# Value copies, attention on half of them, and other orders in the second group and the last two groups

## The chip, the cores and the metric

One Trainium2 chip, eight cores, each with two of the sixteen sequences and all weights. The time is that of the slowest core, in device microseconds, median over runs. No data passes between cores.

## The reference

Per sequence of 1024 tokens with 256 features: a layer norm, linear attention with 16 heads of 16 and features elu + 1, causal, a residual, a second layer norm, and a channel mix with a token shift, a squared relu and a sigmoid gate, with a residual.

```python
x = x + attn(layernorm(x), W_q, W_k, W_v, W_o)
x = x + ffn(layernorm(x), W_r, W_k, W_v, mu_r, mu_k)
# attn: phi = elu(.) + 1; S, z = sums over the chunks before
y = (phi_q @ S + tril(phi_q @ phi_k.T) @ v) / clip(phi_q @ z + rowsum, 1e-6)
# ffn, with x_prev the token before
r = sigmoid((mu_r * x + (1 - mu_r) * x_prev) @ W_r)
k = (mu_k * x + (1 - mu_k) * x_prev) @ W_k
out = r * (relu(k) ** 2 @ W_v)
```

## The kernel before

Each core walks through 8 macros of 256 tokens, two tiles of 128 each; four macros make a sequence. A chunk is 32 tokens, four to a tile. Every engine has its own program, written out by hand, and they meet at counting semaphores. The loop `for i in range(2, MACROS)` is a software pipeline, here called a group: in group i TensorE projects macro i to queries, keys and values, does the attention and output projection of macro i-1, and the channel mix of macro i-2. Most matrix products are split in high and low halves, so each needs a rounded copy (`..._hi`, by ScalarE) and a rest (`..._lo`, by VectorE). LAST is macro 7; the last two macros have functions of their own after the loop (`..._last`), that work tile by tile.

TensorE (lines 1432 to 1460) goes in this order in a group: `queries(i)`, `attend(i-1, 0)`, `keys(i)`, `ffn_keys(i-2)`, `attend(i-1, 1)`, `values(i)`, `turn_y(i-1)`, `ffn_gate(i-2)`, `turn_keys(i)`, `project_out(i-1)`, `scores(i, 0)`, `state_products(i, 0)`, `turn_x(i+1)`, `ffn_values(i-2)`, `scores(i, 1)`, `turn_x2(i-1)`, `state_products(i, 1)`. In the second group (i = 2) the second attention and `turn_y` stand ahead of `values`.

The values. ScalarE writes each macro's values from PSUM in two forms: `values_for_state` (L515), four copies, and `values_for_pairs` (L522), sixteen copies of 32 partitions, one per chunk and slot. Each adds one to `v_ready`; COPIES is 20. `attend(m, t)` has two parts: 32 small matmuls of the masked scores with the values (L1246), the first half of them with chunks 0 and 1, the second with 2 and 3, and 16 with the state (L1258). For t = 0 it waits for all copies of its macro:

```python
if t == 0:
    pe.wait_ge(v_ready, COPIES * (m + 1))
```

ScalarE's order at the end of a group (lines 666 to 679): `half_sigmoid`, the four copies of chunk 0, `round_x(i+1)` (L474, waits for `turn_x`), `copy_sums`, the copies of chunks 1 and 2, `keep_x2T(i-1)` (L540, waits for `turn_x2`), the copies of chunk 3, `round_xk(i-1)`.

The normalisation. `normalise(m, t)` on VectorE (L837 to L843) divides the attention's sums; `turn_y(m)` on TensorE waits for both tiles of it. In the second group `rest_xr(0)` (L909) stands before `normalise(1, 1)`. GpSimd's `parity_q(i)` (L364, writes q_par) waits for `rest_xr`, and its `rstd(i+1)` (L357) stands behind it; VectorE's `normal1(i+1)` waits for that. VectorE's `feature_map` for keys (L805, phi_k) reads two tensors in SBUF.

The end. TensorE runs `turn_x2_last(0)` and `(1)`, which wait for the two tiles' normalised x2, then the value product of macro 6 (L1472, `whole_by_token`), then `ffn_keys_last` of both tiles, `ffn_gate_last` of both, `ffn_values_last` of both. VectorE does, per tile, `time_shift_last` (L972) and `mix_last` for keys, then `gate(6)` (L926), then `mix_last` for the gate of both tiles (L982), `residual(6)`, and `gate_last` of both. ScalarE does `keep_x2T_last` (L602) and `relu_square_last` of both tiles, then `half_sigmoid_last` of both; the first of these waits for `gate(6)`. SyncE stores macro 6 after `residual(6)`, then the last macro tile by tile.

Of the kernel before, what the change touches and what calls it, by code (L numbers as in the profile page):

```python
# [44 lines left out]
def build(nc, x, w_q, w_k, w_v, w_o, f_r, f_k, f_v, mu_r, mu_k, out):  # L45
# [10 lines left out]
    with ctx:  # L56
# [110 lines left out]
        def tokens(b):  # L167

            return b.rearrange("p (t n) -> p t n", t=TILES)
# [278 lines left out]
        def _(act):  # L448
# [20 lines left out]
            def round_x(m):  # L469

                act.wait_ge(pe_xT, m + 1)
                if m >= 1:
                    act.wait_ge(pe_v, m)
                a.activation(xT_hi[:, :], ps_xT, ACT.Copy).then_inc(xT_hi_ready, 1)  # L474
# [39 lines left out]
                    rows = slice(0, (c + 1) * CHUNK)  # L514
                    a.activation(v_state[rows, m % 2, :, c, :, 0:DH], heads[rows], ACT.Copy).then_inc(v_ready, 1)  # L515

            def values_for_pairs(m, chunks):

                pairs = ps_v.rearrange("p t (b s r d) -> p (t b) s r d", s=SLOTS, r=2, d=DH)
                for c in chunks:  # L520
                    for slot in range(SLOTS):
                        a.activation(  # L522
                            v_pair[key_rows(slot, c), m % 2, c].rearrange(
                                "p t b r s w -> p (t b) r s w")[:, :, :, slot, 0:DH],
                            pairs[c * CHUNK:(c + 1) * CHUNK, :, slot], ACT.Copy).then_inc(v_ready, 1)
# [126 lines left out]
            for i in range(2, MACROS):  # L652
                if i >= 3:
                    copy_sums(TILES * i - 1)
                raw(i, ps_q, q_relu, q_exp, pe_q, phi_q_ready, q_raw_ready)
                if i == 2:
                    round_xk(0)
                raw(i, ps_k, k_relu, k_exp, pe_k, phi_k_ready, k_raw_ready)
                round_xr(i - 2)
                relu_keys(i - 2)  # L660
                square(i - 2)
                round_act(i - 2)
                round_y(i - 1)
                values_for_state(i)
                keys_by_token(i)
                half_sigmoid(i - 2)
                values_for_pairs(i, (0,))
                if i + 1 < MACROS:
                    round_x(i + 1)
                    copy_sums(TILES * i)  # L670
                    values_for_pairs(i, (1, 2))
                else:
                    copy_sums(TILES * i)
                    values_for_pairs(i, (1, 2, 3))
                keep_x2T(i - 1)
                if i < LAST:
                    values_for_pairs(i, (3,))
                if i <= SPLIT:
                    round_xk(i - 1)
# [6 lines left out]
                keep_x2T_last(t)  # L686
            for t in range(TILES):
                relu_square_last(t)
            for t in range(TILES):
                half_sigmoid_last(t)  # L690

        @block.vector
        def _(dve):
# [105 lines left out]
            def feature_map(m, exp, relu, phi, raw_done, readers, signal):  # L799

                dve.wait_ge(raw_done, 2 * (m + 1))
                if m >= 1:
                    for reader in readers:
                        dve.wait_ge(reader, m)
                v.scalar_tensor_tensor(out=phi[:, :], in0=exp[:, :], scalar=1.0, in1=relu[:, :],  # L805
                                       op0=ALU.min, op1=ALU.add).then_inc(signal, 1)
# [97 lines left out]
            def rest_xr(m):  # L904

                dve.wait_ge(xr_hi_ready, m + 1)
                if m >= 1:
                    dve.wait_ge(pe_r, m)
                v.tensor_tensor(xr_lo[:, :], xr[:, :], xr_hi[:, :].bitcast(F32),  # L909
                                ALU.subtract).then_inc(xr_lo_ready, 1)  # L910
# [57 lines left out]
            def time_shift_last(t):  # L968

                b = LAST % 2  # L970
                dve.wait_ge(x2T_ready, 2 * (LAST + 1) + t)
                v.tensor_tensor(shift[:, :, t * P:(t + 1) * P], x2T[:, b, :, 1 + t * P:1 + (t + 1) * P],  # L972
                                x2T[:, b, :, t * P:(t + 1) * P], ALU.subtract).then_inc(shift_ready, 1)
# [63 lines left out]
            for i in range(2, MACROS):  # L1037
                normalise(i - 1, 0)
                if i == 2:
                    rest_xk(0)  # L1040
                    f_low(1)
                mix(i - 2, mu_r_sb, xr, xr_hi_ready, xr_ready)
                feature_map(i, q_exp, q_relu, phi_q, q_raw_ready, (q_par_ready,), phi_q_ready)
                rest_xr(i - 2)
                normalise(i - 1, 1)
                if i + 1 < MACROS:
                    statistics1(i + 1)
                feature_map(i, k_exp, k_relu, phi_k, k_raw_ready, (pe_ktok,), phi_k_ready)
                rest_y(i - 1)
                if i + 1 < MACROS:  # L1050
                    normal1(i + 1)
                if i == 2:
                    f_high(2)
                    f_low(2)
                rest_act(i - 2)
                if i >= 3:
                    residual(i - 3)
                residual1(i - 1)
                statistics2(i - 1)
                mask_scores(i, 0)  # L1060
                if i + 1 < MACROS:
                    rest_x(i + 1)
                normal2(i - 1)
                mask_scores(i, 1)
                gate(i - 2)
                if i == LAST:
                    run_last_state()
                time_shift(i - 1)
                if i == LAST:
                    normalise(LAST, 0)  # L1070
                mix(i - 1, mu_k_sb, xk, xk_hi_ready, xk_ready)
                if i <= SPLIT:
                    rest_xk(i - 1)
# [6 lines left out]
            residual1_last(1)  # L1080
            normal2_last(0)
            normal2_last(1)
            for t in range(TILES):
                time_shift_last(t)
                mix_last(t, mu_k_sb, xk, pe_fk, xk_ready)
            gate(LAST - 1)
            for t in range(TILES):
                mix_last(t, mu_r_sb, xr, pe_r, xr_ready)
            residual(LAST - 1)
            for t in range(TILES):  # L1090
                gate_last(t)
# [2 lines left out]
        def _(pe):  # L1094
# [133 lines left out]
            def attend(m, t):  # L1228

                n = TILES * m + t  # L1230
                pe.wait_ge(probs_ready, n + 1)
                if t == 0:
                    pe.wait_ge(v_ready, COPIES * (m + 1))
                    if m >= 1:
                        pe.wait_ge(x2_ready, m)
                elif m < LAST:
                    pe.wait_ge(yn_ready, n)
                else:
                    pe.wait_ge(state_ready, n + 1)
                for half in range(2):  # L1240
                    for blk in range(KB):
                        for low in range(2):
                            for par in range(2):
                                c, g = 2 * half + low, half * PAIRS + SLOTS * blk
                                rows = slice((2 * low + par) * CHUNK, (2 * low + par + 1) * CHUNK)
                                mm(ps_y[n][rows, g:g + SLOTS], probs[:, t, c % 2, c // 2, blk, par],  # L1246
                                   v_pair[:, m % 2, c, t, blk, par],
                                   start=half == 0 and blk == 0, stop=False, skip_group_check=True)
                pe.wait_ge(state_ready, n + 1)
                for half in range(2):  # L1250
                    for blk in range(KB):
                        for low in range(2):
                            c, g = 2 * half + low, half * PAIRS + SLOTS * blk
                            if c == 0 and n % SEQ_TILES == 0:
                                continue
                            prefix = state[:, (n - 1) % STATES, blk, CHUNKS - 1] if c == 0 else \
                                state[:, n % STATES, blk, c - 1]
                            last = mm(ps_y[n][2 * low * CHUNK:2 * (low + 1) * CHUNK, g:g + SLOTS],  # L1258
                                      q_par[:, m % 2, blk, t * CHUNKS + c].rearrange("p r q -> p (r q)"),
                                      prefix, start=False, stop=True, skip_group_check=True)  # L1260
                last.then_inc(pe_y, 1)
# [205 lines left out]
            project_out_last(1)  # L1467
            ffn_gate(LAST - 1)
            turn_x2_last(0)
            turn_x2_last(1)  # L1470
            pe.wait_ge(act_k_ready, LAST)
            whole_by_token(tokens(bank_y[:, :]), f_t[:, FV - FR], act_k).then_inc(pe_fo, 1)  # L1472
            for t in range(TILES):
                ffn_keys_last(t)
            for t in range(TILES):
                ffn_gate_last(t)
            for t in range(TILES):
                ffn_values_last(t)
# [25 lines left out]
```

## Time and profile before

| what | us |
|---|---|
| median of 3 runs | 169.78 |
| lowest and highest | 169.41, 169.95 |
| the profiled execution | 169.68 |
| its span (slowest core) | 168.0 |

A row of the timeline is one instruction or a run of equal ones: its start in us from the span's start, the time from the first start to the last end, engine, line, operation, output and inputs, and the count. What stands in square brackets is how long that engine was idle before it, and what ended the wait. PE is the matmul track of TensorE, PEld its weight loads, DVE is VectorE, ACT ScalarE, POOL GpSimd. Instructions of one engine overlap a little in their recorded times, as they are pipelined. In the chain, "issue" is time in which the engine waited for nothing that the profile names.

### The profile page before, as it was taken

The numbers are of one execution on the slowest core, as the hardware profiler recorded it, in microseconds if no ns is written. First come the engines' busy times: TensorE is split into PE (matmuls) and PEld (weight loads), VectorE is DVE, ScalarE is ACT, GpSimd is POOL, SyncE is SP. The second block draws the span as 40 slices with busy tenths as digits, with TensorE's granted clock in tenths as the row PEclk, the third lists the DMA queues.
The fourth block names the chain that finished last, engine by engine and source line by source line (L and its number), as shares of the span: only waits on it lengthen the run. The fifth ranks groups of instructions, "written<-read, shape, count | busy, mean of one in ns | idle before, by whom it ended". The sixth has DMA issues, their size and how long they took to land.

```text
span 168.0 us, 7412 instructions; the slowest of 8 cores (166.7 to 168.0 us)
## 1 busy us (share of the span) xinstructions
PE 156.8 (93%) x3140; PEld 141.7 (84%) x3140; DVE 139.7 (83%) x367; ACT 118.8 (71%) x300; POOL 62.7 (37%) x76
## 2 busy tenths in 40 slices
PE   5999999988799999999999999999999999989892
PEld 5998877776699899988998899889998899868691
DVE  5579979878997888988899789988898886899853
ACT  8655965776586876887787886888689779833350
POOL 5596266413241346053422245134605440400200
PEclk9999999999999999999999999999999999999999
DMA  4984000020000000230003000400010001101011
GB/s 130 197 239 124 4 4 4 6 66 0 4 0 4 4 6 0 67 68 4 0 6 125 8 0 0 129 6 4 4 62 6 4 0 41 29 4 64 0 66 62
DMA packets 6849, 6.51 MB, mean 39 GB/s; under 512 B 928, under 2 KB 6816, under 8 KB 6816
## 3 DMA queue, kind: packets, MB, share of 16 engines
q1 hardware_dynamic: 6816, 6.03, 12.5%
q8 instruction: 25, 0.41, 1.1%
q14 instruction: 8, 0.07, 0.2%
HBM read 3.93 MB, written 2.10 MB: 36 GB/s over the span
## 4 chain that ended last, share of the span: by engine, by line
PE 71%; DVE 11%; issue 10%; POOL 4%; ACT 3%; POOLq 1%; DVEq 0%
PE bank L1118 16%; PE bank L1127 14%; PE bank_scores L1222 6%; PE bank_kv L1201 5%; PE bank_y L1127 4%; PE bank_y L1246 4%; PE bank_y L1258 4%; PE bank_kv L1148 3%; PE bank L1157 2%; PE bank L1289 2%; PE bank L1185 2%; PE bank L1270 2%; DVE phi_k L805 1%; PE bank L1135 1%; POOL q_par L364 1%
## 5 line engine op out<-in xcount | busy, mean ns | idle before, releaser
L522 ACT ACTIVATE v_pair<-bank 32x128 f32<-32x128 f32 x120 | 32.8, 273 | 2.7
L357 POOL TENSOR_TENSOR rstd<-ve,minus_half 128x2 f32<-128x2 f32 x15 | 12.5, 832 | 37.3 <-DVE ve L777 37.2
L364 POOL TENSOR_TENSOR q_par<-phi_q,par_mask 128x1024 f32<-128x1024 f32 x8 | 15.5, 1942 | 18.0 <-DVE xr_lo L909 16.5
L515 ACT ACTIVATE v_state<-bank 32x512 f32<-32x512 f32 (+3 forms) x32 | 16.1, 577 | 2.8 <-PE bank L1127 2.8
L387 POOL TENSOR_TENSOR state<-kv_run,pair_mask 128x544 f32<-128x544 f32 x15 | 17.2, 1148 | 1.2
L383 POOL TENSOR_TENSOR kv_run<-kv_raw,kv_run 128x136 f32<-128x136 f32 x13 | 7.2, 556 | 26.1 <-PE bank_y L1258 11.5
L1118 PE MATMUL bank<-xT_hi,w_hi 128*128 128x256 f32 x64 | 14.4, 306 | 0.2 <-DVE xT_lo L797 0.2
L1222 PE MATMUL bank_scores<-q_par,phi_k 32*32 32x64 f32 x1024 | 13.9, 222 | 0.0
L1222 PEld LDWEIGHTS bank_scores<-q_par,phi_k 32*32 32x32 f32 x1024 | 11.2, 103 | 2.3 <-issue 0.3
L1246 PE MATMUL bank_y<-v_pair,probs 128*32 128x68 f32 x480 | 10.4, 225 | 2.5 <-issue 1.7
L1118 PE MATMUL bank<-xT_hi,w_lo 128*128 128x256 f32 x64 | 12.8, 280 | 0.0
L1118 PE MATMUL bank<-xT_lo,w_hi 128*128 128x256 f32 x64 | 12.7, 280 | 0.0
L815 DVE TENSOR_TENSOR probs<-bank_scores,causal 128x512 f32<-128x512 f32 x16 | 11.1, 691 | 1.7 <-PE bank_scores L1222 1.6
L1246 PEld LDWEIGHTS bank_y<-v_pair,probs 128*32 128x32 f32 x480 | 8.0, 109 | 4.9 <-issue 3.9
L1118 PEld LDWEIGHTS bank<-xT_hi,w_hi 128*128 128x128 f32 x64 | 9.7, 188 | 1.5 <-issue 0.3
L1201 PE MATMUL bank_kv<-v_state,k_par 128*32 128x68 f32 x512 | 10.9, 224 | 0.0
L1258 PE MATMUL bank_y<-state,q_par 128*64 128x68 f32 x232 | 10.4, 230 | 0.0
L1201 PEld LDWEIGHTS bank_kv<-v_state,k_par 128*32 128x32 f32 x512 | 8.2, 108 | 2.1 <-issue 1.2
L1118 PEld LDWEIGHTS bank<-xT_hi,w_lo 128*128 128x128 f32 x64 | 9.8, 188 | 0.0
L1118 PEld LDWEIGHTS bank<-xT_lo,w_hi 128*128 128x128 f32 x64 | 9.8, 188 | 0.0
L1258 PEld LDWEIGHTS bank_y<-state,q_par 128*64 128x64 f32 x232 | 8.3, 136 | 1.5
L532 ACT ACTIVATE yT_hi<-bank 128x512 fp32r<-128x512 f32 x7 | 4.2, 599 | 7.2 <-PE bank L1270 7.2
(195 smaller groups left out, 449.9 us busy)
## 6 DMA issues: line engine op xcount, KB each, us to landing
x_sb<-in_L_attn_x_dram SPq DMA_DIRECT2D x8, 256.0 KB, 4.7
out_dram<-out_sb SPq DMA_DIRECT2D x7, 256.0 KB, 2.5
w_nat<-in_L_attn_W_q_dram SPq DMA_DIRECT2D x1, 256.0 KB, 3.2
w_nat<-in_L_attn_W_k_dram SPq DMA_DIRECT2D x1, 256.0 KB, 5.8
w_nat<-in_L_attn_W_v_dram SPq DMA_DIRECT2D x1, 256.0 KB, 6.2
w_nat<-in_L_attn_W_o_dram SPq DMA_DIRECT2D x1, 256.0 KB, 6.8
w_nat<-in_L_ffn_W_r_dram SPq DMA_DIRECT2D x1, 256.0 KB, 7.4
w_nat<-in_L_ffn_W_k_dram SPq DMA_DIRECT2D x1, 256.0 KB, 8.4
```

What stands on the lines that cost most here:

```text
L357: g.tensor_tensor(out[:, :], ve[:, :], minus_half[:, :], ALU.pow).then_inc(signal, 1)
L364: g.tensor_tensor(q_par[:, m % 2].rearrange("p b g r q -> p (b g) r q"), phi_q[:, :, :].rearrange("p b (g q) -> p (b g) q", q=CHUNK).unsqu ...
L387: g.tensor_tensor(by_slot(n), wide(kv_run[:, n % 2]), slot_mask, ALU.mult).then_inc(state_ready, 1)
L515: a.activation(v_state[rows, m % 2, :, c, :, 0:DH], heads[rows], ACT.Copy).then_inc(v_ready, 1)
L522: a.activation(v_pair[key_rows(slot, c), m % 2, c].rearrange("p t b r s w -> p (t b) r s w")[:, :, :, slot, 0:DH], pairs[c * CHUNK:(c + 1) ...
L815: v.tensor_tensor(probs[:, t].rearrange("p l h b r q -> p l (h b r) q"), bank_scores[:, :, t * half:(t + 1) * half].rearrange("p l (g q) - ...
L1118: last = mm(ps[:, m], w[:, n, c, m * P:(m + 1) * P], o[:, c], start=j == 0, stop=j == len(parts) - 1)
L1127: last = mm(ps[:, t], o[:, c, t * P:(t + 1) * P], w[:, n, c], start=j == 0, stop=j == len(parts) - 1)
L1201: last = mm(ps_kv[32 * g:32 * g + 32, blk], k_par[:, m % 2, par, t, at:at + 32], heads[:, blk, g, par], start=blk == 0 and par == 0, stop= ...
L1222: last = mm(bank_scores[key_rows(slot, c), low, at:at + 2 * CHUNK], phi_k[rows, blk, first:first + CHUNK], q_par[rows, m % 2, blk, t * CHU ...
L1246: mm(ps_y[n][rows, g:g + SLOTS], probs[:, t, c % 2, c // 2, blk, par], v_pair[:, m % 2, c, t, blk, par], start=half == 0 and blk == 0, sto ...
L1258: last = mm(ps_y[n][2 * low * CHUNK:2 * (low + 1) * CHUNK, g:g + SLOTS], q_par[:, m % 2, blk, t * CHUNKS + c].rearrange("p r q -> p (r q)" ...
```

## The change

ScalarE: in groups 2 to 6 the copies of chunk 1 for slots 0 and 1 move ahead of `round_x(i+1)`; those for slots 2 and 3 and chunk 2 stay behind `copy_sums`. TensorE: `attend(m, 0)` for m of 1 and more waits at first for all copies but the last eight (chunks 2 and 3), and for all of them before its second half. VectorE, second group: `normalise(1, 1)` ahead of `rest_xr(0)`. The end: TensorE does the value product of macro 6 between the two `turn_x2_last`, and keys and gate tile by tile; VectorE does the gate mix of tile 0 right after its key mix, and `gate(6)` between the two mixes of tile 1; ScalarE does `half_sigmoid_last` of tile 0 before `relu_square_last` of tile 1.

```diff
--- before.py
+++ after.py
@@ -514,11 +514,11 @@
                     rows = slice(0, (c + 1) * CHUNK)
                     a.activation(v_state[rows, m % 2, :, c, :, 0:DH], heads[rows], ACT.Copy).then_inc(v_ready, 1)
 
-            def values_for_pairs(m, chunks):
+            def values_for_pairs(m, chunks, slots=range(SLOTS)):
 
                 pairs = ps_v.rearrange("p t (b s r d) -> p (t b) s r d", s=SLOTS, r=2, d=DH)
                 for c in chunks:
-                    for slot in range(SLOTS):
+                    for slot in slots:
                         a.activation(
                             v_pair[key_rows(slot, c), m % 2, c].rearrange(
                                 "p t b r s w -> p (t b) r s w")[:, :, :, slot, 0:DH],
@@ -666,9 +666,11 @@
                 half_sigmoid(i - 2)
                 values_for_pairs(i, (0,))
                 if i + 1 < MACROS:
+                    values_for_pairs(i, (1,), (0, 1))
                     round_x(i + 1)
                     copy_sums(TILES * i)
-                    values_for_pairs(i, (1, 2))
+                    values_for_pairs(i, (1,), (2, 3))
+                    values_for_pairs(i, (2,))
                 else:
                     copy_sums(TILES * i)
                     values_for_pairs(i, (1, 2, 3))
@@ -686,7 +688,6 @@
                 keep_x2T_last(t)
             for t in range(TILES):
                 relu_square_last(t)
-            for t in range(TILES):
                 half_sigmoid_last(t)
 
         @block.vector
@@ -1041,8 +1042,11 @@
                     f_low(1)
                 mix(i - 2, mu_r_sb, xr, xr_hi_ready, xr_ready)
                 feature_map(i, q_exp, q_relu, phi_q, q_raw_ready, (q_par_ready,), phi_q_ready)
+                if i == 2:
+                    normalise(1, 1)
                 rest_xr(i - 2)
-                normalise(i - 1, 1)
+                if i > 2:
+                    normalise(i - 1, 1)
                 if i + 1 < MACROS:
                     statistics1(i + 1)
                 feature_map(i, k_exp, k_relu, phi_k, k_raw_ready, (pe_ktok,), phi_k_ready)
@@ -1080,12 +1084,13 @@
             residual1_last(1)
             normal2_last(0)
             normal2_last(1)
-            for t in range(TILES):
-                time_shift_last(t)
-                mix_last(t, mu_k_sb, xk, pe_fk, xk_ready)
+            time_shift_last(0)
+            mix_last(0, mu_k_sb, xk, pe_fk, xk_ready)
+            mix_last(0, mu_r_sb, xr, pe_r, xr_ready)
+            time_shift_last(1)
+            mix_last(1, mu_k_sb, xk, pe_fk, xk_ready)
             gate(LAST - 1)
-            for t in range(TILES):
-                mix_last(t, mu_r_sb, xr, pe_r, xr_ready)
+            mix_last(1, mu_r_sb, xr, pe_r, xr_ready)
             residual(LAST - 1)
             for t in range(TILES):
                 gate_last(t)
@@ -1230,7 +1235,7 @@
                 n = TILES * m + t
                 pe.wait_ge(probs_ready, n + 1)
                 if t == 0:
-                    pe.wait_ge(v_ready, COPIES * (m + 1))
+                    pe.wait_ge(v_ready, COPIES * (m + 1) - (2 * SLOTS if m >= 1 else 0))
                     if m >= 1:
                         pe.wait_ge(x2_ready, m)
                 elif m < LAST:
@@ -1238,6 +1243,8 @@
                 else:
                     pe.wait_ge(state_ready, n + 1)
                 for half in range(2):
+                    if t == 0 and half == 1 and m >= 1:
+                        pe.wait_ge(v_ready, COPIES * (m + 1))
                     for blk in range(KB):
                         for low in range(2):
                             for par in range(2):
@@ -1467,12 +1474,11 @@
             project_out_last(1)
             ffn_gate(LAST - 1)
             turn_x2_last(0)
-            turn_x2_last(1)
             pe.wait_ge(act_k_ready, LAST)
             whole_by_token(tokens(bank_y[:, :]), f_t[:, FV - FR], act_k).then_inc(pe_fo, 1)
+            turn_x2_last(1)
             for t in range(TILES):
                 ffn_keys_last(t)
-            for t in range(TILES):
                 ffn_gate_last(t)
             for t in range(TILES):
                 ffn_values_last(t)
```

## Rows read from the trace of the kernel before

**Rows 1.** The page's part 1: busy us (share of the span) and instructions, whole span.

```profile
PE 156.8 (93%) x3140; PEld 141.7 (84%) x3140; DVE 139.7 (83%) x367; ACT 118.8 (71%) x300; POOL 62.7 (37%) x76
```

**Rows 2.** The chain that ended last, in order of time: start us, us, what.

```profile
58.48 0.16 issue
...
76.56 0.21 issue
...
130.94 0.20 issue
```

**Rows 3.** Timeline, group 4: start us, us, engine, line, operation, count [idle before <-releaser].

```profile
89.72 0.60 ACT L474 ACTIVATE xT_hi<-bank 128x512 fp32r<-128x512 f32 x1 [0.70 <-PE bank L1157]
...
90.52 2.36 ACT L522 ACTIVATE v_pair<-bank 32x128 f32<-32x128 f32 x8
...
92.41 0.51 PEld L1201 LDWEIGHTS bank_kv<-v_state,k_par 128*32 128x32 f32 x32 [0.17 <-issue]
...
93.62 1.18 ACT L522 ACTIVATE v_pair<-bank 32x128 f32<-32x128 f32 x4
...
94.90 0.68 PE L1246 MATMUL bank_y<-v_pair,probs 128*32 128x68 f32 x32 [0.20 <-issue]
```

**Rows 4.** Timeline, group 4, TensorE, around the second tile's attention.

```profile
80.72 0.40 PE L1118 MATMUL bank<-xk_hi,f_lo 128*128 128x256 f32 x2
...
81.05 0.68 PE L1246 MATMUL bank_y<-v_pair,probs 128*32 128x68 f32 x32
```

**Rows 5.** Timeline, second group: VectorE, GpSimd and TensorE around the normalisation.

```profile
43.70 0.68 DVE L805 SCALAR_TENSOR_TENSOR phi_q<-q_exp,q_relu 128x512 f32<-128x512 f32 x1
...
44.48 0.69 DVE L909 TENSOR_TENSOR xr_lo<-xr,xr_hi 128x512 fp32r<-128x512 f32 x1
...
45.09 0.17 DVE L837 TENSOR_SCALAR den<-bank_y 128x16 f32<-128x16 f32 x1
45.25 1.90 POOL L364 TENSOR_TENSOR q_par<-phi_q,par_mask 128x1024 f32<-128x1024 f32 x1 [5.76 <-DVE xr_lo L909]
...
45.92 0.74 DVE L768 BATCH_NORM_STATS2 stats<-x_sb 128x6 f32<-128x256 f32 x2
...
46.06 0.66 PE L1270 MATMUL bank<-ident,yn 128*128 128x128 f32 x4 [1.20 <-DVE yn L843]
...
47.09 0.68 DVE L805 SCALAR_TENSOR_TENSOR phi_k<-k_exp,k_relu 128x512 f32<-128x512 f32 x1
...
51.47 0.69 DVE L860 TENSOR_TENSOR x<-x_sb,bank_y 128x512 f32<-128x512 f32 x1 [0.70 <-PE bank_y L1127]
```

**Rows 6.** Timeline, last group: the attention of its first tile and VectorE behind it.

```profile
147.52 0.68 PE L1246 MATMUL bank_y<-v_pair,probs 128*32 128x68 f32 x32 [0.42 <-issue]
...
148.87 0.17 DVE L837 TENSOR_SCALAR den<-bank_y 128x16 f32<-128x16 f32 x1
```

**Rows 7.** Timeline, ahead of the loop: GpSimd and VectorE at the same time.

```profile
25.96 1.89 POOL L364 TENSOR_TENSOR q_par<-phi_q,par_mask 128x1024 f32<-128x1024 f32 x1
...
26.13 2.27 DVE L805 SCALAR_TENSOR_TENSOR phi_k<-k_exp,k_relu 128x512 f32<-128x512 f32 x1
```

**Rows 8.** Timeline, the end: TensorE, ScalarE and VectorE of the last two groups.

```profile
157.39 0.44 PE L1358 MATMUL bank_scores<-ident,xn 128*128 128x128 f32 x2 [0.42 <-DVE xn L965]
...
157.66 1.89 PE L1142 MATMUL bank_y<-f_t,act_k 128*128 128x256 f32 x8
157.87 0.38 ACT L602 ACTIVATE x2T<-bank_scores 128x256 f32<-128x256 f32 x1 [0.37 <-PE bank_scores L1358]
...
158.52 0.41 DVE L972 TENSOR_TENSOR shift<-x2T 128x256 f32<-128x256 f32 x1
...
160.20 1.14 DVE L982 SCALAR_TENSOR_TENSOR xr<-shift,mu_r_sb,x2T 128x128 f32<-128x128 f32 x4
...
161.18 1.89 PE L1378 MATMUL bank<-f_t,xr 128*128 128x256 f32 x8
...
162.91 1.03 PE L1386 MATMUL bank<-f_t,act_k 128*128 128x256 f32 x4
```

## The prediction

> **What bounds the kernel now.** First the busy shares of the page: TensorE is busy 156.8 of 168.0 us [rows 1]; the reader is to see that little but its own gaps can be won. Then the chain that ended last, in order of time: from group 3 to the last group it is TensorE without a break but for one "issue" piece of 0.16 to 0.21 us in every group, five in all (0.16, then 0.21, then three of 0.20), 18.1 us apart ((130.94 + 0.20 - 58.48 - 0.16) / 4) [rows 2]. Then the timeline around one of them: ScalarE's last four value copies run from 93.62 for 1.18 us, to 94.80, and the attention of the tile before starts at 94.90 after 0.20 us idle [rows 3]. So that gap waits for `v_ready`, which `attend(m, 0)` (L1233) asks for whole, all 20 copies, although its first half reads chunks 0 and 1 alone. The other stalls on the path are local: TensorE stands 1.20 us before `turn_y(1)` in the second group [rows 5] and 0.42 us before `turn_x2_last(1)` [rows 8]. The sum is made against the profiled execution, 169.68 us with a span of 168.0; it lies 0.10 below the median of the runs, so 0.10 is added at the end.
>
> **1. Attention on half of the copies (attend of macros 2 to 6).** The attention could start as soon as its queries are through. Where this stage follows other projections without a stall, its first matmul starts before the last one's recorded end: 81.05 against 80.72 + 0.40, an overlap of 0.07 [rows 4]. A gap of 0.20 is thus worth 0.27: four of them 1.08, and the first (0.16 + 0.07) 0.23, together **1.31**. The second half still asks for all 20. It starts about 0.3 later (half of the 0.68 that 32 such matmuls take [rows 4]), and the copies end earlier (2), so it should not wait. The same attention in the last group has a larger gap, 0.42 at 147.52 [rows 6], but that costs nothing: VectorE reads its sums at 148.87 with no idle time before, coming straight from other work. That one I set at zero.
> The new wait stands on TensorE seven times (macros 1 to 7), before 16 small matmuls. Its price when already met is in no row by itself. From below it is 0. From above I take the 0.17 us that a weight load sits idle before the state products, which begin with a wait [rows 3]: 7 x 0.17 = 1.19. I take 0, since the attention at 81.05 starts behind waits too and overlaps [rows 4].
>
> **2. Two copies ahead of `round_x`.** Eight copies take 2.36 us, 0.295 each [rows 3]. Two, 0.59, go into the 0.70 us that ScalarE stands idle before `xT_hi` [rows 3]; 0.11 stays over. Six copies then run before `keep_x2T`, which can come up to 0.59 earlier, and so do the last four. By itself this would also close the gap of (1), so the two edits share one gain and I count it once. No queue but ScalarE's is touched; on VectorE the time shift only gets its input sooner. TensorE work per group stays, and the gains of five groups add up because everything later is released by TensorE.
>
> **3. Second group: `normalise(1, 1)` ahead of `rest_xr(0)`.** `phi_q` runs 43.70 to 44.38 and `normalise(1, 1)` begins at 45.09 and gives way to the next instruction at 45.92, 0.83 later [rows 5]. Instructions overlap by about 0.08, so it can begin at 44.30, 0.79 earlier, and `turn_y(1)` with it. But `xr_lo` then starts at 44.30 + 0.83 = 45.13, not 44.48: 0.65 later, and GpSimd's `q_par`, which waits for it, runs 45.90 to 47.80, not 45.25 to 47.15 [rows 5]. VectorE comes to `phi_k` at 45.13 + (45.09 - 44.48) + (47.09 - 45.92) = 46.91, in the middle of that. What this costs can be seen ahead of the loop: `phi_k` began at 26.13 while `q_par` ran from 25.96 to 27.85, and took 2.27, ending 0.55 after `q_par` [rows 7]. So `phi_k` ends at 48.35, not 47.77: 0.58 late, and GpSimd's next power as well, for which VectorE's next normalisation waits. VectorE had 0.70 to spare before the residual at 51.47 [rows 5]; 0.12 is left. TensorE's 0.79 shrinks to **0.12** at `turn_x2(1)`, which waits for the normalisation behind that residual. Bounds: 0.79 if VectorE does not hold it, and -0.1 if the overlaps go the other way.
> The Trainium skill (SBUF — State Buffer, SBUF: two separate sides) says that GpSimd and a VectorE instruction with two SBUF inputs hold one port pair exclusively, for a whole instruction. By it `phi_k` would start only after `q_par` and need its whole 0.68, to 48.48 or later, and this term would be 0 instead of 0.12. The wait at 26.13 agrees in kind, the 0.55 left after it is a little less than a whole one [rows 7].
>
> **4. The last two groups.** `turn_x2_last(0)` starts at 157.39 - 0.42 - 0.44 = 156.53 [rows 8]. The value product now follows it at once, 0.27 behind as at 157.66 [rows 8], at 156.80, and takes 1.73 (eight such matmuls: 161.18 to 162.91). Then `turn_x2_last(1)` starts at 158.53, 1.14 later than before, and ScalarE's copy at 157.87 + 1.14 = 159.01, ending 159.39 [rows 8]. On VectorE, shift, xk mix and gate take 158.52 to 160.20, 1.68 [rows 8]: from 159.42 they last to 161.10, and the two instructions of tile 1's xr mix (half of four: 1.14 with overlaps, so 0.61) end at 161.71. `ffn_gate_last(1)` starts at about 161.77 and lasts 0.87 (half of 1.73): the last products begin at 162.63 instead of 162.91 [rows 8]. That is **0.28**. If TensorE never waited it would be there after 156.80 + (162.91 - 157.39) = 162.32, a gain of 0.59: the upper bound. Below, 0.2 may be lost, if the copy or a mix comes later than that. What is late next: xr of tile 1, behind the gate. ScalarE's tanh of tile 0 now stands before the relu of tile 1 and waits for that gate, until about 161.2; tanh, relu and square then have until the second value product, about 163.5. The residual of the group before and its store on SyncE's queue move 0.4 later (161.71 against 160.20 + 1.14); they are still ahead of the last tiles' stores, so I set that at nothing.
>
> **Sum:** 1.31 + 0.12 + 0.28 = 1.71; 169.68 - 1.71 = 167.97, and 0.10 for the median: 168.07, forecast **168.1 us**.
>
> **The rivals.**
> A. Forecast, 167.6 to 168.7.
> B. VectorE keeps up in group 2 and the whole 0.79 stays: 168.07 - 0.67 = 167.4. For it: the reordering does free TensorE's 1.20 us stall [rows 5]. Against: `q_par` and `phi_k` meet [rows 7].
> C. The mid-attention wait breaks the stream: 168.07 + 1.19 = 169.3. For: the 0.17 [rows 3]. Against: the overlap at 81.05 [rows 4].
> D. The change does not do what it says in the steady groups, because another wait stands right behind `v_ready` there: 168.07 + 1.31 = 169.4. Against: the attention starts 0.10 after the last copy's end (94.90 after 94.80 [rows 3]), which is what a wait for the copies looks like.
> E. Slower: ScalarE cannot use the idle 0.70, the two copies hold up `round_x` and with it the chain to VectorE's normalisation and `turn_x2`, which has next to no slack. With the whole 0.59 lost in five groups: 168.07 + 2.95 = 171.0; it decides the sign from about 0.45 a group. Against: 0.59 against 0.70, with copies that vary little.
>
> **How the numbers follow.** A 0.67, B 0.10, C 0.07, D 0.10, E 0.06. About 0.3% (0.5 us) is what a measurement of this kernel tells from no change. A, B and half of C lie beyond it: faster 0.80. D and the other half of C: same 0.14. E: slower 0.06. The range takes in B and C and the bounds of (3) and (4): 167.3 to 169.3; outside are E and part of D.
>
> **What would show it.** In the changed profile the "issue" pieces before the attention are gone and a group is about 17.86 us long, not 18.13; ScalarE's idle time before `xT_hi` shrinks from 0.70 to about 0.1. In group 2 the stall before `turn_y(1)` falls to about 0.4, and a new one of about 0.4 to 0.6 stands before `turn_x2(1)`, with `phi_k` at over 1 us. In the tail 0.42 is gone and a short wait for xr stands before `ffn_gate_last(1)`. I am wrong if a new gap appears inside the attention, if `xT_hi` starts later after its transposes, or if TensorE's group stays at 18.1.

## The result and the profile after

The changed kernel takes 167.41 us (median of 4 runs, 167.27 to 168.04) against 169.69 for the kernel before in the same comparison. The ratio of the mean times is 0.9873, 95% interval 0.9843 to 0.9903. Two runs of the experiments below, 185.88 us with the attention and copy edits and 182.33 us with the copies alone, showed a lower granted clock on one die and are left out of all medians and ratios. The profiled execution of the changed kernel took 167.37 us, 2.31 less than the one of before, with a span of 165.6. The forecast was 168.1: the time is inside the range, 0.1 above its lower end and 0.7 below the forecast, and it lies below the band of the forecast's own mechanism (rival A, 167.6 to 168.7). Both profiled executions are divided at the same events to see where the 2.31 went (start times of TensorE's work, from the two timelines):

| event | before | after | gained so far | in this stage |
|---|---|---|---|---|
| `turn_y(0)`, ahead of any change | 29.83 | 29.76 | 0.07 | 0.07 |
| `turn_y(1)`, second group | 46.06 | 45.20 | 0.86 | 0.79 |
| `turn_x2(1)`, second group | 55.58 | 55.10 | 0.48 | -0.38 |
| `attend(2, 0)` | 58.63 | 57.90 | 0.73 | 0.25 |
| `attend(6, 0)` | 131.15 | 129.26 | 1.89 | 1.16 |
| `turn_x2_last(0)` | 156.53 | 154.50 | 2.03 | 0.14 |
| last value products | 162.91 | 160.55 | 2.36 | 0.33 |

The first row lies ahead of the changed work and differs from run to run (29.29 to 30.34 in the profiled runs shown here); behind the last row 0.05 is given back. Five attention gaps are thus worth 1.41 (0.25, then 0.29 each), the second group 0.41, the last group 0.14, the tail 0.33.

**The steady groups.** The chain of waits of the changed kernel, start, length, what:

```profile
56.37 1.60 PE bank L1123 x12
57.97 0.61 PE bank_y L1253 x32
...
74.23 1.61 PE bank L1123 x12
75.83 0.61 PE bank_y L1253 x32
...
127.72 1.61 PE bank L1123 x12
129.33 0.61 PE bank_y L1253 x32
```

Where before had "issue" pieces [rows 2], the attention (L1253) now begins where the queries end: 56.37 + 1.60 = 57.97, and so at the other four. A group is (129.33 - 57.97) / 4 = 17.84 us long, not 18.13. The timeline of the changed kernel in group 4 shows what ScalarE does for it:

```profile
88.69 0.60 ACT L474 ACTIVATE xT_hi<-bank 128x512 fp32r<-128x512 f32 x1
...
91.38 0.51 PEld L1206 LDWEIGHTS bank_kv<-v_state,k_par 128*32 128x32 f32 x32 [0.17 <-issue]
...
92.20 1.18 ACT L522 ACTIVATE v_pair<-bank 32x128 f32<-32x128 f32 x4
...
93.27 0.40 PE L1123 MATMUL bank<-xT_hi,w_lo 128*128 128x256 f32 x2
...
93.60 0.68 PE L1253 MATMUL bank_y<-v_pair,probs 128*32 128x68 f32 x32
```

Against [rows 3]: the 0.70 of idle time is gone from the row of `xT_hi`, the last four copies end at 93.38, and the attention starts at 93.60, 0.07 before the recorded end of the queries. In these groups all 20 copies are there before it starts, so neither of its waits holds anything.

**The second group.** Timeline of the changed kernel, VectorE, GpSimd and TensorE:

```profile
45.06 0.68 DVE L910 TENSOR_TENSOR xr_lo<-xr,xr_hi 128x512 fp32r<-128x512 f32 x1
...
45.20 0.66 PE L1277 MATMUL bank<-ident,yn 128*128 128x128 f32 x4 [0.41 <-DVE yn L844]
...
45.82 1.90 POOL L364 TENSOR_TENSOR q_par<-phi_q,par_mask 128x1024 f32<-128x1024 f32 x1 [6.40 <-DVE xr_lo L910]
...
46.73 1.02 DVE L778 TENSOR_SCALAR ve<-mv 128x2 f32<-128x2 f32 x1
...
47.66 0.68 DVE L806 SCALAR_TENSOR_TENSOR phi_k<-k_exp,k_relu 128x512 f32<-128x512 f32 x1
...
51.24 0.68 DVE L861 TENSOR_TENSOR x<-x_sb,bank_y 128x512 f32<-128x512 f32 x1
...
53.72 0.68 DVE L798 TENSOR_TENSOR xT_lo<-bank,xT_hi 128x512 fp32r<-128x512 f32 x1
54.01 0.85 PE L1227 MATMUL bank_scores<-q_par,phi_k 32*32 32x64 f32 x64
54.32 0.73 DVE L875 TENSOR_SCALAR xn<-x,mv,rstd 128x256 f32<-128x256 f32 x2
...
55.10 0.66 PE L1296 MATMUL bank<-ident,xn 128*128 128x128 f32 x4 [0.24 <-DVE xn L875]
```

TensorE's stall before `turn_y(1)` falls from 1.20 [rows 5] to 0.41. GpSimd's `q_par` and VectorE's work meet, but the instruction that pays is `ve`, with two elements a partition: it takes 1.02 us and ends with `q_par` (47.75 and 47.72); `phi_k` begins at 47.66 and has its plain 0.68. A new stall of 0.24 stands before `turn_x2(1)`.

**The last group.** Timeline of the changed kernel, TensorE's weight loads and VectorE at the attention of macro 7:

```profile
145.54 0.28 PEld L1253 LDWEIGHTS bank_y<-v_pair,probs 128*32 128x32 f32 x16 [0.31 <-ACT v_pair L522]
...
146.24 0.69 DVE L882 TENSOR_TENSOR shift<-x2T 128x512 f32<-128x512 f32 x1
...
146.85 0.17 DVE L838 TENSOR_SCALAR den<-bank_y 128x16 f32<-128x16 f32 x1
```

Here the second half of the attention does wait, 0.31 for the last copies; its first half was issued ahead of that. `den` starts 0.08 before the recorded end of `shift`, as back-to-back instructions of VectorE do.

**The end.** Timeline of the changed kernel, last two groups:

```profile
154.50 0.44 PE L1365 MATMUL bank<-ident,xn 128*128 128x128 f32 x2
...
154.77 1.89 PE L1147 MATMUL bank_y<-f_t,act_k 128*128 128x256 f32 x8
...
156.50 0.38 PE L1365 MATMUL bank_scores<-ident,xn 128*128 128x128 f32 x2
...
157.33 0.42 DVE L973 TENSOR_TENSOR shift<-x2T 128x256 f32<-128x256 f32 x1 [0.23 <-ACT x2T L602]
...
158.33 0.68 DVE L927 SCALAR_TENSOR_TENSOR gated<-tanh_r,bank_y 128x512 f32<-128x512 f32 x1
...
158.93 0.61 DVE L983 SCALAR_TENSOR_TENSOR xr<-shift,mu_r_sb,x2T 128x128 f32<-128x128 f32 x2
...
159.59 0.73 PEld L1385 LDWEIGHTS bank<-f_t,xr 128*128 128x128 f32 x4 [0.15 <-DVE xr L983]
...
160.55 1.03 PE L1393 MATMUL bank<-f_t,act_k 128*128 128x256 f32 x4
```

The 0.42 before `turn_x2_last(1)` [rows 8] is gone; TensorE now waits for the gate mix of tile 1, which stands behind `gate(6)` on VectorE.

### The profile page after: what moved, and what is told of

Same layout as the page of the kernel before. It is cut to its first block, busy times and chain, and to the rows that moved or that the text cites. A ratio compares the mean times of both kernels' runs of the same rounds, so it can differ in the third digit from the quotient of the medians.

```text
span 165.6 us, 7412 instructions; the slowest of 8 cores (164.6 to 165.6 us)
## 1 busy us (share of the span) xinstructions
PE 156.3 (94%) x3140; PEld 140.7 (85%) x3140; DVE 140.0 (85%) x367; ACT 118.7 (72%) x300; POOL 62.4 (38%) x76
## 4 chain that ended last, share of the span: by engine, by line
PE 63%; DVE 15%; issue 10%; DMA 5%; POOL 3%; ACT 1%; SPq 1%; DVEq 0%; POOLq 0%
PE bank L1123 15%; PE bank L1132 12%; PE bank_scores L1227 5%; DMA x_sb<-in_L_attn_x_dram 5%; PE bank_kv L1206 4%; PE bank_y L1265 4%; PE bank_y L1253 4%; PE bank_y L1132 3%; PE bank L1296 2%; DVE phi_k L806 2%; PE bank L1190 2%; PE bank L1162 2%; PE bank L1277 1%; DVE stats L769 1%; PE bank L1140 1%
## 5 line engine op out<-in xcount | busy, mean ns | idle before, releaser
L1253 PE MATMUL bank_y<-v_pair,probs 128*32 128x68 f32 x480 | 10.6, 226 | 1.1 <-DVE yn L844 0.8
L1253 PEld LDWEIGHTS bank_y<-v_pair,probs 128*32 128x32 f32 x480 | 7.9, 109 | 3.3 <-issue 1.3
```

## The experiments

The kernel before took 169.65 to 169.88 us beside these runs. Gains of a stage are read between the events of the table above, so that the start of a run drops out.

**The attention and the copies, alone on the kernel before.**

```diff
+                    values_for_pairs(i, (1,), (0, 1))
                     round_x(i + 1)
                     copy_sums(TILES * i)
-                    values_for_pairs(i, (1, 2))
+                    values_for_pairs(i, (1,), (2, 3))
+                    values_for_pairs(i, (2,))
...
-                    pe.wait_ge(v_ready, COPIES * (m + 1))
+                    pe.wait_ge(v_ready, COPIES * (m + 1) - (2 * SLOTS if m >= 1 else 0))
...
+                    if t == 0 and half == 1 and m >= 1:
+                        pe.wait_ge(v_ready, COPIES * (m + 1))
```

> Only the two edits to the value copies (attention issued on half of them, two copies ahead of round_x); second group and end as before. Theory (the three parts are separate): the five gaps before the first tile's attention close for 0.25 to 0.31 us each, 1.45 together, and 0.10 more in the last group where VectorE waited a little for the attention's sums: 1.55 us less than before, ratio 0.991; the stalls of 1.20 before turn_y(1) and 0.42 before turn_x2_last(1) stay. Rival (the second group's gain comes from the copies, that run earlier there, and not from the normalisation): 1.9 us less, with turn_x2(1) about 0.4 earlier in this kernel.

Measured: 168.12 us, ratio 0.9912 (0.9896 to 0.9928), 1.54 us less than before. From `turn_x2(1)` to `attend(6, 0)` it gains 1.44 (55.60 to 129.73, where before has 55.58 to 131.15), and 0.15 more up to `turn_x2_last(0)`. `turn_x2(1)` itself is no earlier than before, so the second group's gain is not the copies'. The attention's wait for copies was the bound of these groups.

**The second group alone.**

```diff
+                if i == 2:
+                    normalise(1, 1)
                 rest_xr(i - 2)
-                normalise(i - 1, 1)
+                if i > 2:
+                    normalise(i - 1, 1)
```

> Only normalise(1, 1) ahead of rest_xr(0) in the second group. Theory: turn_y(1) comes 0.79 us earlier, and turn_x2(1) about 0.4 earlier, as in the changed kernel; the whole is 0.4 us shorter, ratio 0.9976, and the five gaps of 0.16 to 0.21 stay. Rival (the 0.4 needs ScalarE's earlier copies as well): turn_x2(1) at most 0.12 earlier, as the prediction had it, and no difference that the times show.

Measured: 169.05 us, 0.9960 (0.9947 to 0.9972), 0.61 us less. `turn_x2(1)` starts 0.41 earlier net of the start, as in the whole change; the first attention gap closes too (`attend(2, 0)` 0.64 earlier, at 57.99), which fits ScalarE's copies getting time from TensorE's stall before `turn_x2(1)`. The parts alone give 1.54 + 0.61 + 0.37 (the tail, next) = 2.52, the whole 2.28. The traces give a reason: the first attention gap (0.22 of this run's gain behind `turn_x2(1)`) is closed in two of the parts, and counted twice in their sum. The difference of 0.24 is within the intervals of the four ratios.

**The tail alone.**

```diff
-            turn_x2_last(1)
             pe.wait_ge(act_k_ready, LAST)
             whole_by_token(tokens(bank_y[:, :]), f_t[:, FV - FR], act_k).then_inc(pe_fo, 1)
+            turn_x2_last(1)
...
+            mix_last(0, mu_r_sb, xr, pe_r, xr_ready)
+            time_shift_last(1)
+            mix_last(1, mu_k_sb, xk, pe_fk, xk_ready)
             gate(LAST - 1)
-            for t in range(TILES):
-                mix_last(t, mu_r_sb, xr, pe_r, xr_ready)
+            mix_last(1, mu_r_sb, xr, pe_r, xr_ready)
```

with TensorE's and ScalarE's last loops joined as in the change.

> Only the new order of the last two groups. Theory: the 0.42 before turn_x2_last(1) goes, a short wait for the gate mix of tile 1 comes, and the last products begin 0.32 us earlier counted from turn_x2_last(0): 0.3 us less, ratio 0.998. Rival (the end was bound by something else, the stores for one): the products come earlier and the span does not.

Measured: 169.29 us, 0.9985 (0.9975 to 0.9996), 0.37 us less, with an interval that ends just under 1; from `turn_x2_last(0)` to the last value products 6.06 us, not 6.38.

**The split wait without the moved copies.** Of the first diff only the lines of `v_ready`.

> Only the attention issued on half of the copies; ScalarE's order as before. Theory (either of the two edits closes the gap by itself, as the second half is reached about 0.3 us after the first): nearly all of the 1.55 us, at least 1.3; the last copies end when they did, so a remainder of up to 0.05 us a group may stand before the second half. Rival (both are needed): the first half starts early, the second waits for the last copies, and less than half of the gain is left, 0.5 us.

Measured: 168.07 us, 0.9910 (0.9896 to 0.9925), 1.59 us less: all that both edits gave. Timeline of this kernel in group 4:

```profile
92.97 1.18 ACT L522 ACTIVATE v_pair<-bank 32x128 f32<-32x128 f32 x4
...
93.99 0.68 PE L1248 MATMUL bank_y<-v_pair,probs 128*32 128x68 f32 x32
```

The reader is to see that the attention starts at 93.99 while the last copy runs to 94.15, and that its 32 matmuls still take 0.68.

**The moved copies without the split wait.** Of the first diff only the lines of `values_for_pairs`.

> Only the two copies ahead of round_x; the attention still waits for all 20. Theory (either edit closes the gap alone): the last copies end up to 0.4 us earlier in a group, more than the 0.28 that the attention alone gave back, so the five gaps close here too and the last group gains nothing: 1.3 to 1.5 us less, ratio 0.992. Rival (the copies move by less, as keep_x2T still waits for TensorE's transposes): 0.1 us or less a group, 0.5 us in all.

Measured: 168.26 us, 0.9916 (0.9898 to 0.9934), 1.39 us less. Timeline of this kernel in group 4:

```profile
92.88 1.18 ACT L522 ACTIVATE v_pair<-bank 32x128 f32<-32x128 f32 x4
...
94.27 0.68 PE L1248 MATMUL bank_y<-v_pair,probs 128*32 128x68 f32 x32
```

The last copies end at 94.06, before the attention starts. In the loop it gains the same 1.44 (55.80 to 129.93); from `attend(6, 0)` to `turn_x2_last(0)` only 0.03, where the kernels with the split gain 0.14 or 0.15. So either edit closes the five gaps, and the last group's share belongs to the split.

**Waits that are already met.** On the changed kernel:

```diff
                         for low in range(2):
+                            pe.wait_ge(v_ready, COPIES * (m + 1) - (2 * SLOTS if half == 0 and m >= 1 else 0))
                             for par in range(2):
```

> The changed kernel with eight more waits on the value copies in every attention's first part, one before each pair of blocks of four matmuls, always met already: 128 in all over the 16 attentions. Theory (a met wait in the stream costs nothing that lasts): 32 small matmuls still take 0.61 us from the first to the state's first, and the time stays within 0.2 us of the changed kernel's. Rival (each costs up to the 0.17 us that bounded it): up to 21 us more; at 0.02 us each 2.5 us more.

Measured in one run: 167.18 us with 128 waits more. Timeline of this kernel, the attention of group 4 (the view ends at 94.2, within the second row):

```profile
93.34 0.68 PE L1254 MATMUL bank_y<-v_pair,probs 128*32 128x68 f32 x32
...
93.95 0.45 PE L1266 MATMUL bank_y<-state,q_par 128*64 128x68 f32 x7
```

From first to first it is 0.61, as without them (57.97 to 58.58 in the chain after). From `turn_y(0)` to the last value products this kernel takes 130.92 us (29.50 to 160.42) and the changed kernel 130.79: at most 0.13 for all 128 waits, 0.001 us each. The 0.17 of [rows 3] isn't its price: that idle time of the weight loads still stands at 91.38 in the changed kernel, and TensorE's matmuls run on.

**A small `q_par` in the second group.** On the changed kernel, GpSimd writes an eighth of macro 2's `q_par`; most of that macro's attention is left out.

```diff
+                if m == 2:
+                    g.tensor_tensor(
+                        q_par[:, 0, :, 0:1].rearrange("p b g r q -> p (b g) r q"),
...
```

> The changed kernel, with GpSimd's q_par of macro 2 cut to an eighth of its elements (the rest keeps what was there, so macro 2's attention is left out for the most part). Theory (the shared port: q_par holds VectorE up in the second group and thereby eats part of the 0.79): VectorE's ve takes 0.18 us instead of 1.02, the residual after it starts when project_out ends, 0.5 us earlier, and turn_x2(1) comes 0.25 to 0.35 us earlier than in the changed kernel, with no stall of TensorE before it. Rival (VectorE's own order sets the end, with one more instruction group ahead of rest_xr): ve keeps its 1.02 or turn_x2(1) does not move.

Measured in one run: 166.97 us. Timeline of this kernel, TensorE, GpSimd and VectorE, second group:

```profile
45.22 0.66 PE L1284 MATMUL bank<-ident,yn 128*128 128x128 f32 x4 [0.40 <-DVE yn L851]
...
45.84 0.40 POOL L365 TENSOR_TENSOR q_par<-phi_q,par_mask 128x128 f32<-128x128 f32 x1 [6.40 <-DVE xr_lo L917]
...
46.75 0.17 DVE L785 TENSOR_SCALAR ve<-mv 128x2 f32<-128x2 f32 x1
46.84 0.69 DVE L813 SCALAR_TENSOR_TENSOR phi_k<-k_exp,k_relu 128x512 f32<-128x512 f32 x1
...
54.71 0.66 PE L1303 MATMUL bank<-ident,xn 128*128 128x128 f32 x4
```

`ve` is back at 0.17. From `turn_y(1)` to `turn_x2(1)` it takes 9.49 us, where before takes 9.52 and the changed kernel 9.90. The 0.38 to 0.41 between these is what `q_par`'s meeting with `ve` costs; without it the whole 0.79 would stay.

**The gate mix of tile 1 ahead of `gate(6)`.** On the changed kernel:

```diff
             mix_last(1, mu_k_sb, xk, pe_fk, xk_ready)
-            gate(LAST - 1)
             mix_last(1, mu_r_sb, xr, pe_r, xr_ready)
+            gate(LAST - 1)
```

> The changed kernel with tile 1's gate mix ahead of gate(6) at the end. Theory (the last products wait for that mix, behind the gate): ffn_gate_last(1) starts 0.4 to 0.6 us earlier, until TensorE's own work sets it; tanh of tile 0 waits for the later gate, and relu and square of tile 1 stand behind it, which have some 0.9 us until the second value product; 0.2 to 0.3 us less than the changed kernel. Rival (the relu of tile 1 becomes the bound behind tanh): the first product comes earlier, the second does not, and the time stays.

Measured: 166.99 us, 0.9846 (0.9826 to 0.9866) of before. Timeline of this kernel, the end:

```profile
157.85 0.61 DVE L983 SCALAR_TENSOR_TENSOR xr<-shift,mu_r_sb,x2T 128x128 f32<-128x128 f32 x2
158.01 1.14 PE L1375 MATMUL bank_kv<-xk,f_t 128*128 128x128 f32 x8
158.38 0.68 DVE L927 SCALAR_TENSOR_TENSOR gated<-tanh_r,bank_y 128x512 f32<-128x512 f32 x1
158.98 1.03 PE L1385 MATMUL bank<-f_t,xr 128*128 128x256 f32 x4
...
159.85 1.03 PE L1393 MATMUL bank<-f_t,act_k 128*128 128x256 f32 x4
```

The gate products follow the keys at once, and the stage from `turn_x2_last(0)` (154.02) to the value products takes 5.83 us, 0.22 less than in the changed kernel. That is the lowest time here of a kernel that does all the work; its interval overlaps with the changed kernel's, so the 0.22 rests on the two traces.

**Two ways around the meeting, on that kernel.** First, GpSimd's power for macro 3 ahead of `q_par`:

```diff
+                if i == 2:
+                    rstd(3, ve1, rstd1, ve1_ready, rstd1_ready)
                 parity_q(i)
-                if i + 1 < MACROS:
+                if 2 < i < MACROS - 1:
                     rstd(i + 1, ve1, rstd1, ve1_ready, rstd1_ready)
```

> The kernel with tile 1's gate mix ahead of gate(6), and in the second group GpSimd's power for macro 3 ahead of q_par instead of behind it. Theory (whichever of GpSimd and VectorE comes second waits for the other's whole instruction): ve and phi_k run unhindered (0.18 and 0.68 us), but q_par now meets VectorE's normalisation of macro 3 and the casts behind it; either the second of the two normalisations stands for q_par's 1.9 us and turn_x2(1) comes about 0.9 us later than without this edit, or q_par waits for VectorE and scores(2, 0) come up to 2 us later. Rival (the order of GpSimd's two instructions is what cost the 0.4): turn_x2(1) comes 0.3 to 0.4 us earlier, as with the small q_par.

Second, `q_par` not held until `xr_lo`:

```diff
-                pool.wait_ge(xr_lo_ready, i - 1)
+                if i > 2:
+                    pool.wait_ge(xr_lo_ready, i - 1)
```

> The kernel with tile 1's gate mix ahead of gate(6), and in the second group GpSimd's q_par no longer held until xr_lo: it starts at once behind phi_q. Theory (the same): q_par runs 1.4 us earlier and ve goes unhindered, but xr_lo, with two inputs in SBUF, now stands until q_par ends and takes 1.8 us instead of 0.68; turn_y(1) keeps its time, as the normalisation reads PSUM and is not held, and turn_x2(1) comes 0.2 to 0.3 us later than without this edit. Rival (a shorter wait somewhere else in the group, VectorE has idle time there): turn_x2(1) earlier by 0.1 or more.

Measured in one run each: 167.59 and 167.89 us, against 166.60 for the profiled execution of the kernel that they start from. Of these 0.99 and 1.29 us, 0.27 and 1.05 stand already at `turn_y(0)`, ahead of the edits (29.56 and 30.34, not 29.29), so the edits are judged by the stage: from `turn_y(1)` to `turn_x2(1)` they take 10.63 and 10.16 us, not 9.90, and cost 0.73 and 0.26. Timeline of the first, second group:

```profile
47.82 1.89 POOL L364 TENSOR_TENSOR q_par<-phi_q,par_mask 128x1024 f32<-128x1024 f32 x1
47.89 2.30 DVE L794 TENSOR_SCALAR xn<-x_sb,mv,rstd 128x256 f32<-128x256 f32 x2
```

and of the second:

```profile
44.97 1.89 POOL L364 TENSOR_TENSOR q_par<-phi_q,par_mask 128x1024 f32<-128x1024 f32 x1 [4.97 <-DVE phi_q L807]
...
45.64 1.77 DVE L911 TENSOR_TENSOR xr_lo<-xr,xr_hi 128x512 fp32r<-128x512 f32 x1
```

Each moves the meeting to a larger VectorE instruction: `xn` takes 2.30 in place of 0.74, `xr_lo` 1.77 in place of 0.68. Each ends about half a microsecond after `q_par`, at 50.19 against 49.71 and at 47.41 against 46.86.

## Why the prediction came out as it did

The sum was 0.66 too high against the median of the runs: 0.29 in the second group, 0.10 in the loop, 0.14 in the last group, 0.05 in the tail, 0.02 from the two ends of the table, and 0.06 because the profiled execution lies 0.04 below its runs' median, where 0.10 was added. The four terms all missed on the same side.

**1. Attention, 1.31 forecast, 1.41 measured.** The mechanism holds: each of the two edits alone closes the gaps (1.44 each), so `v_ready` was the wait. A gap was priced at 0.20 + 0.07, which is what the attention's start gains against the queries in group 4; the whole group shortened by 0.29. The remaining 0.02 a group isn't traced to a row. The price 0 for the new wait holds in the run with 128 met ones, up to 0.13 for all of them; rival C (1.19) is out.

**The step "the same attention in the last group costs nothing" failed.** It was set at zero because VectorE read the sums at 148.87 "with no idle time before" [rows 6]. In the changed kernel `den` starts 0.08 before the recorded end of `shift`; in the kernel before it started 0.01 behind that end [rows 6], so it had waited some 0.09:

```profile
148.17 0.69 DVE L881 TENSOR_TENSOR shift<-x2T 128x512 f32<-128x512 f32 x1
```

The runs with the split gain 0.14 to 0.15 there, and `den` starts 0.08 to 0.09 before the end of `shift` in them. The run with the copies alone gains 0.03, and there `den` still starts 0.01 behind that end (147.62 against 146.92 + 0.69).

**2. Copies, nothing of their own in the loop: held.** ScalarE's idle time before `xT_hi` was forecast to shrink from 0.70 to 0.11; in the trace after, the copies before it end at 88.58 and `xT_hi` starts at 88.69. Of the 0.59 by which the last four copies could come earlier, some 0.4 is seen: they end 0.29 before the recorded end of the queries (93.38 against 93.67), where they ended 0.10 behind it before (94.80 against 94.70), since ScalarE now stands 0.23 before `keep_x2T`, waiting for `turn_x2`. Rival E, slower by 2.95, needed `round_x` to be late: the run with the copies alone gained 1.39. Rival D needed another wait behind `v_ready`, and no issue piece is left in the chain of the steady groups.

**3. Second group, 0.12 forecast, 0.41 measured: the term that missed most.** The first part held: 0.79 earlier at `turn_y(1)`, `q_par` at 45.82 (forecast 45.90), `phi_k` ending at 48.34 (forecast 48.35) in a run that starts 0.07 earlier, the residual 0.16 earlier net of that start (forecast 0.12). The detail that `phi_k` would take over 1 us did not: the prediction passed over the small `ve` ahead of it, which also reads SBUF, and that one was held. So the end of `phi_k` agrees in part by luck: a whole `phi_k` stands behind `ve`, 0.62 beyond the end of `q_par`, where the prediction had a held `phi_k` end 0.55 beyond it. The size failed behind the residual, where the prediction took the path to be VectorE's alone. Rows of the kernel before, timeline of the second group, show what else stood there:

```profile
53.46 0.60 ACT L474 ACTIVATE xT_hi<-bank 128x512 fp32r<-128x512 f32 x1 [1.18 <-PE bank L1157]
...
54.09 0.69 DVE L797 TENSOR_TENSOR xT_lo<-bank,xT_hi 128x512 fp32r<-128x512 f32 x1
54.70 0.73 DVE L874 TENSOR_SCALAR xn<-x,mv,rstd 128x256 f32<-128x256 f32 x2
...
54.77 0.88 PE L1222 MATMUL bank_scores<-q_par,phi_k 32*32 32x64 f32 x64
55.58 0.66 PE L1289 MATMUL bank<-ident,xn 128*128 128x128 f32 x4
```

`probs` ended at 54.03 there, and with the usual overlap `xT_lo` could have begun at 53.95; it waited 0.14, for TensorE's transposes by way of `xT_hi`, which ended at 54.06. And `xn` was done at 55.43, while TensorE was in the scores until 55.6: in the changed kernel TensorE starts 0.05 after `xn`'s end, here 0.15. Both waits were TensorE's lateness, which the new order takes away: 0.16 + 0.14 + 0.10 = 0.40. That is read from the traces; no run tried these two waits by themselves.

The Trainium skill (SBUF — State Buffer, SBUF: two separate sides) says that GpSimd and a VectorE instruction that needs the shared port pair exclude each other for the whole instruction, and it names a two-port mode beside two SBUF inputs. The trace agrees: `ve`, 0.17 us alone, ended with `q_par` after 1.02. The prediction had drawn the two inputs from it and so looked at `phi_k`; by that reading the term was 0, and the runs show neither 0 nor 0.79.

So rival B's number, 167.4, is the time that came, but by coincidence and not by B's way: VectorE did not keep up, and the small `q_par` shows the 0.41 that it lost.

**4. Tail, 0.28 forecast, 0.33 measured.** `turn_x2_last(1)` starts 2.00 us after `turn_x2_last(0)`, as forecast, and what is late next is the gate mix of tile 1, as forecast: moving it ahead of the gate gives 0.22 more, 0.55 in all, of the 0.59 of the upper bound. The term was 0.05 too small.

## What to carry to other kernels

Where one engine is the chain, a gap that repeats in every group is worth its length plus the usual overlap, and two edits that close the same gap must be counted once: try each alone. A wait is not excluded by a row that shows no idle time: compare the start with the overlap that back-to-back instructions of that engine have. When an engine is made earlier, follow the path past the first other engine, since its own lateness may sit in the waits further on.

## What the runs showed of the hardware

A VectorE instruction of two elements a partition, 0.17 us alone, took 1.02 while GpSimd's 1.90 us product ran and ended with it, and one that is held shows as a long instruction, not as idle time. Two `BATCH_NORM_STATS2` on SBUF were not held: in the kernel before they ran wholly within that product (from 45.92, the product from 45.25 to 47.15 [rows 5]) and took 0.74 together, as they do elsewhere (0.75 at 51.96 in the changed kernel). Nor were the two aggregates at 46.45 and 46.55 in the midst of the product of the changed kernel (0.18 and 0.15). With 128 more waits that were already met, between small matmuls on TensorE, 32 such matmuls still took 0.61 us from their first to the next part's first.
